# Output stage of an attention and feed-forward block: three low parts move to GpSimd, one stands beside each norm's root

## The chip, the cores and the metric

The kernel is one program that runs on all 8 NeuronCores of one Trainium2 chip. Each core has TensorE (matrix products, with a separate weight load), VectorE, ScalarE, GpSimd and the queues of its DMA engines. The metric is the device time of the slowest core in microseconds; lower is better. The cores don't exchange data: each takes half of one batch entry (512 of 1024 rows).

## The reference

```python
def layernorm(x):                        # no gain, no shift
    return (x - mean(x)) / sqrt(var(x) + 1e-5)

def fp4(x):                              # blocks of 16 along the last axis
    scale = max(max(abs(block)) / 6, 1e-12)
    return round_to_grid(block / scale) * scale      # grid 0 .5 1 1.5 2 3 4 6

def attn(q_in, ctx):                     # 16 heads of 64, 1601 keys
    a = softmax(((q_in @ Wq + bq) (ctx @ Wk + bk)^T) / 8)
    return (a @ (ctx @ Wv + bv)) @ Wo + bo

x = x + attn(layernorm(x), ctx_1024)
z = fp4(layernorm(x))
h = silu(z @ fp4(w_gate)^T) * (z @ fp4(w_up)^T)      # 512 -> 1408
x = x + fp4(h) @ fp4(w_down)^T
```

x is (4, 1024, 512), all in float32.

## The kernel before

The program has four stages, each a block of its own with a barrier of all engines behind it: the projections, the attention, the **output stage** (`project_out`) and the feed-forward stage (`ffn`). The change lies in the output stage alone, and there in `project_out`.

**Two parts.** Products are made at float32 accuracy from two rounded parts of each operand. ScalarE writes the high part (a copy that rounds), and the low part is the original minus the high part. A product is then three matmuls: high by high, high by low, low by high. To transpose, TensorE turns four blocks of 128 x 128 into one of four PSUM banks (`tbank`), ScalarE makes the high part from the bank (line 1325, or 1154 for weights), VectorE the low part (line 1384, or 1159 for weights). Such a turned item holds its bank until its low part is made. GpSimd has no way to PSUM.

**What is turned.** `("o", i)`, eight halves of the attention's output, two for each of the four tiles of 128 rows; `("w", i)`, ten weight items of the first part of the feed-forward layer, of which 0 to 5 are gate and up weights (512 columns) and 6 to 9 are down weights (384 columns); `("x", t)`, the four quantised tiles. GpSimd first multiplies a weight item's packed grid by its scales (`WeightTurner.scale`, line 1137), into a ring of three buffers, so item n waits until item n - 3 is turned.

**Down items** already go another way: ScalarE leaves a full copy of the bank beside the high part (line 1319, into buffers of `first.hidden` that are not yet in use), and GpSimd subtracts (`low_of_down`, line 1241). `by_copy` lists the uses whose bank is free when the copy is made.

**Norm of tile t** (`norm`, on VectorE): add the product and the residual (line 1341), statistics (1343), a one-element memset that lets them settle (1345), aggregate (1346), add the constant to the variance (1348); ScalarE makes the root (line 1328); VectorE takes its reciprocal and refines it in four small steps (`refine`, lines 710 to 718), normalises (1352) and prepares the quantising (`Quantiser.prepare`, lines 93 to 108: block maxima, scale, reciprocal, product by the reciprocal, the power of two for rounding). GpSimd rounds (`Quantiser.round`, lines 116 to 120), for the last tile VectorE itself.

**The order** is written out by hand, one list for TensorE, ScalarE and VectorE; each engine takes its share of it in that sequence:

```python
order = [("o", 0), ("o", 1), ("o", 2), ("o", 3), ("product", 0), ("o", 4), ("o", 5), ("w", 0), ("w", 1), ("norm", 0),
         ("product", 1), ("w", 2), ("w", 3), ("o", 6), ("o", 7), ("norm", 1), ("product", 2), ("w", 4), ("w", 5),
         ("x", 0), ("norm", 2), ("product", 3), ("gate", 0), ("x", 1), ("silu", 0), ("norm", 3), ("w", 6), ("w", 7),
         ("gate", 1), ("silu", 1), ("w", 8), ("w", 9), ("x", 2), ("x", 3)]
```

"product" t (line 1284) makes the attention's output projection of a tile, "gate" t (line 1295) the first gate and up products of a quantised tile, into PSUM banks `obank` 2t and 2t + 1. Gate t therefore needs the turned tile x t with its low part, and the sum of norm 2t + 1, which frees the banks. The silu of a gate (line 1331) and the root need different function tables in ScalarE; their loads are put in by the compiler. GpSimd has an order of its own in its block: weight scalings, the bias sums (line 1233), roundings and the four subtractions for the down weights.

## Time and profile before

| | us |
|---|---|
| median of 3 runs | 690.6 (688.97 to 692.53) |
| the profiled execution | 692.63 |
| its longest core (2), first to last instruction | 690.8 |
| its other cores | 683.7 to 689.6 |
| output stage on core 2, first turning to the barrier | about 521 to 578 |

| engine | busy us of core 2 | share |
|---|---|---|
| TensorE | 630.7 | 91% |
| VectorE | 548.8 | 79% |
| GpSimd | 450.9 | 65% |
| ScalarE | 348.2 | 50% |

The shares are means over four stages with different limits. For a change within one stage the views that count are the timelines of that stage: for each engine its instructions in order of time with their start, duration and the idle time before them. "DVE" is VectorE, "ACT" ScalarE, "POOL" GpSimd, "PE" TensorE. Two rows of one engine may overlap a little, since an instruction starts while the one ahead of it drains. Where a row is merged (x2), its duration covers all of them.

### The profile page before, as it was taken

To read this page: it belongs to the slowest core of one execution; us is meant where nothing else is said; L and a number is where in the kernel's file an instruction comes from. 1 tells how busy PE (TensorE), PEld (TensorE's weight loads), DVE (VectorE), ACT (ScalarE), POOL (GpSimd) and SP (SyncE) were. 2 spreads that over 40 slices of the span, in tenths; PEclk is the share of its full clock that TensorE was granted. 3 is DMA by queue.
4 is the path that set the end of the run, shared out by engine and by line. 5 is a ranking of instruction groups with operands and counts; after the bars stand their busy time and mean duration, and the time that the engine had idled before them with its cause. 6 is when DMAs were issued, how large, how long until landed. Compare 5 with 4: busy or idle time off the path is not lost. (4 is left out here: it accounts for less than half of the span.)

```text
span 690.8 us, 9738 instructions; the slowest of 8 cores (683.7 to 690.8 us)
## 1 busy us (share of the span) xinstructions
PE 630.7 (91%) x3151; PEld 521.0 (75%) x3151; DVE 548.8 (79%) x1007; ACT 348.2 (50%) x636; POOL 450.9 (65%) x394
## 2 busy tenths in 40 slices
PE   4989899879886999999999999999998975899997
PEld 4889788667764777777777777777767864799996
DVE  3399599998865988888888899888746889867675
ACT  4343223232314877777778788777875241222221
POOL 2028486585945987787777787777855565865752
PEclk9999999999998999999999999999998997999999
DMA  7979868679898956566666655654212000000001
GB/s 165 327 255 234 306 223 281 229 237 322 225 250 219 217 126 137 129 131 151 152 152 152 140 124 131 135 131 103 66 58 77 1 0 1 0 1 1 2 1 61
DMA packets 63461, 97.62 MB, mean 141 GB/s; under 512 B 6065, under 2 KB 43058, under 8 KB 63410
## 3 DMA queue, kind: packets, MB, share of 16 engines
q1 hardware_dynamic: 61122, 88.34, 47.8%
q0 software_dynamic: 2288, 8.66, 4.4%
q8 instruction: 25, 0.41, 0.3%
q14 instruction: 26, 0.21, 0.1%
HBM read 63.87 MB, written 32.00 MB: 139 GB/s over the span
## 5 line engine op out<-in xcount | busy, mean ns | idle before, releaser
L846 POOL TENSOR_TENSOR att_acc<-att_acc,att_p_hi 128x512 f32<-128x512 f32 x157 | 202.2, 1288 | 36.6 <-ACT att_p_hi L988 17.8
L988 ACT ACTIVATE att_p_hi<-att_s_bank 128x512 fp32r<-128x512 f32 x208 | 124.9, 601 | 63.0 <-PE att_s_bank L906 57.7
L1021 DVE TENSOR_TENSOR att_p_lo<-att_s_bank,att_p_hi 128x512 fp32r<-128x512 f32 x208 | 140.0, 673 | 13.2 <-ACT att_s_bank L990 12.2
L990 ACT ACTIVATE att_s_bank<-att_s_bank 128x512 f32<-128x512 f32 x208 | 124.8, 600 | 0.0
L240 DVE TENSOR_REDUCE front_pmax<-att_c_bank 128x1 f32<-128x512 f32 x175 | 117.4, 671 | 5.7 <-PE att_c_bank L230 5.7
L465 POOL TENSOR_TENSOR proj_a<-proj_a,proj_magic 128x1024 f32<-128x1024 f32 (+1 forms) x19 | 40.0, 2103 | 67.3 <-DVE proj_magic L657 67.1
L525 PE MATMUL proj_obank<-proj_w_hi,front_arena 128*128 128x512 f32 x208 | 69.0, 409 | 2.1 <-DVE front_stage L688 2.1
L525 PE MATMUL proj_obank<-front_arena,proj_w_hi 128*128 128x384 f32 (+2 forms) x224 | 60.9, 354 | 6.9 <-DVE front_stage L690 6.9
L905 PE MATMUL att_s_bank<-front_arena 128*128 128x512 f32 x143 | 60.2, 421 | 6.2 <-PEq L309 5.9
L906 PE MATMUL att_s_bank<-front_arena 128*128 128x512 f32 x143 | 57.2, 400 | 0.0
L916 PE MATMUL att_o_bank<-att_p_hi,front_arena 128*128 128x512 f32 x143 | 56.8, 398 | 0.0
L926 PE MATMUL att_l_bank<-att_p_lo,front_arena 128*66 128x512 f32 x143 | 54.7, 394 | 0.0
L230 PE MATMUL att_c_bank<-front_arena 128*128 128x512 f32 x115 | 47.1, 411 | 3.5 <-DVE front_nmax_rows L1035 3.3
L525 PEld LDWEIGHTS proj_obank<-proj_w_hi,front_arena 128*128 128x128 f32 x208 | 40.6, 195 | 12.4 <-DVE front_stage L688 2.6
L525 PEld LDWEIGHTS proj_obank<-front_arena,proj_w_hi 128*128 128x128 f32 x224 | 42.8, 198 | 8.4 <-DVE front_arena L611 4.0
L525 PE MATMUL proj_obank<-proj_w_lo,front_arena 128*128 128x512 f32 x104 | 42.3, 407 | 0.0
L588 ACT ACTIVATE front_stage<-proj_obank,proj_bk 128x384 fp32r<-128x384 f32 (+2 forms) x32 | 18.8, 594 | 46.2 <-DMA dram_k_parts<-front_stage 41.1
L525 PE MATMUL proj_obank<-front_arena,proj_w_lo 128*128 128x384 f32 (+2 forms) x112 | 39.3, 351 | 0.0
L905 PEld LDWEIGHTS att_s_bank<-front_arena 128*128 128x128 f32 x143 | 27.4, 192 | 15.7 <-issue 7.3
L586 ACT ACTIVATE front_stage<-proj_obank 128x512 fp32r<-128x512 f32 x26 | 15.1, 597 | 47.6 <-DMA dram_v_parts<-front_stage 30.9
L1471 POOL TENSOR_TENSOR kept_hidden<-kept_hidden,ffn_magic 128x384 f32<-128x384 f32 (+1 forms) x16 | 15.0, 940 | 34.6 <-DVE ffn_magic L1603 34.6
L230 PEld LDWEIGHTS att_c_bank<-front_arena 128*128 128x128 f32 x115 | 22.1, 192 | 18.2 <-DVE front_nmax_rows L1035 7.6
(234 smaller groups left out, 1607.3 us busy)
## 6 DMA issues: line engine op xcount, KB each, us to landing
dram_v_parts<-front_stage SPq DMA_DIRECT2D x26, 512.0 KB, 4.2
front_arena<-dram_k_parts SPq DMA_DIRECT2D x33, 400.5 KB, 6.6
front_arena<-dram_v_parts SPq DMA_DIRECT2D x11, 832.0 KB, 9.4
dram_k_parts<-front_stage SPq DMA_DIRECT2D x16, 384.0 KB, 4.2
proj_a<-in_w_gate_up POOLq DMA_DIRECT2D x11, 512.0 KB, 6.6
front_arena<-dram_q_parts SPq DMA_DIRECT2D x36, 128.0 KB, 7.3
att_val<-dram_v_parts SPq DMA_DIRECT2D x5, 832.0 KB, 8.9
dram_q_parts<-front_stage SPq DMA_DIRECT2D x8, 512.0 KB, 10.4
```

Source lines behind the costliest of these rows:

```text
L230: return nc.tensor.matmul(bank[:], tiles.query_c[:, qt * P:(qt + 1) * P], tiles.key_b[:, c * self.WIDE:(c + 1) * self.WIDE], start=True, s ...
L240: return self.nc.vector.tensor_reduce(self.pmax[h % 2][:, qt, c:c + 1], bank[:], AX.X, ALU.max)
L465: nc.gpsimd.tensor_tensor(slot, slot, mag, ALU.add).then_inc(snapped, 1)
L525: last = nc.tensor.matmul(bank[:, 0:n], lhs, rhs, start=(k == 0 and s == v == 0), stop=(k == DK - 1 and s == 1))
L846: nc.gpsimd.tensor_tensor(acc[h % 2][:], acc[h % 2][:], p_hi[e % HI_RING][:].bitcast(F32), ALU.add).then_inc(summed, 1)
L905: nc.tensor.matmul(bank[:], tiles.key_a[:, keys], tiles.query_a[:], start=True, stop=False)
L906: nc.tensor.matmul(bank[:], tiles.key_b[:, keys], tiles.query_b[:], start=False, stop=True).then_inc(scored, 1)
L916: nc.tensor.matmul(o_bank[h % O_RING][:], heads[h % HEAD_RING].val[:, t, 0:2 * DH], p_hi[e % HI_RING][:], start=(t == 0), stop=(t == KT - ...
L926: nc.tensor.matmul(l_bank[0:ROW, :], heads[h % HEAD_RING].val[:, t, DH:DH + ROW], p_lo[e % LO_RING][:], start=(t == 0), stop=(t == KT - 1) ...
L988: nc.scalar.activation(p_hi[e % HI_RING][:], s_bank[e % S_RING][:], ACT.Exp, scale=DH ** -0.5).then_inc(hi_made, 1)
L990: nc.scalar.activation(s_bank[e % S_RING][:], s_bank[e % S_RING][:], ACT.Exp, scale=DH ** -0.5).then_inc(exped, 1)
L1021: nc.vector.tensor_tensor(p_lo[e % LO_RING][:], s_bank[e % S_RING][:], p_hi[e % HI_RING][:].bitcast(F32), ALU.subtract).then_inc(lo_made, 1)
```

## The change

- The low parts of gate-up items 3, 4 and 5 are made by GpSimd, as those of the down items were: ScalarE leaves a full copy of each in new buffers `full`, and GpSimd subtracts. The three subtractions stand behind the rounding of tile 0 (item 3), and behind the scalings of items 6 and 7 (items 4 and 5). The scaling of item 8 moves from ahead of the rounding of tile 1 to behind it. Gate 0 and gate 1 wait for the three.
- The root is made from the aggregate's variance directly, with the constant 1e-5 as the activation's bias (`eps`, a memset at the start of VectorE's block). The activation waits for two semaphores, `eps_set` and `root_in`. VectorE still adds the constant for its refinement, now behind the release of the root.
- While ScalarE makes the root, VectorE makes one low part: w 1 in norm 0, o 7 in norm 1, x 0 in norm 2, x 1 in norm 3. These leave their former places, ahead of the norm's sum. The refinement has four small instructions after the root instead of five.
- The product of gate and up of the second tile waits for the first subtraction of a down item, whose copy lies in the buffer that it writes.

```diff
     WO_ROWS = KF // WO_PARTS
-    LN = 9
+    LN = 8
+    GIVEN = 3
+    BESIDE_ROOT = [("w", 1), ("o", 7), ("x", 0), ("x", 1)]
 
...
         turner.ident = ident
-        turner.by_copy = {use for use, (kind, i) in enumerate(uses) if kind == "w" and i >= GU}
+        turner.by_copy = {use for use, (kind, i) in enumerate(uses) if kind == "w" and i >= GIVEN}
+        full = [m.sb(f"full{i}", [P, DIM]) for i in range(GU - GIVEN)]
+        eps = m.sb("eps", [P, 1])
         turned, t_hi, t_lo, copied = turner.turned, turner.hi, turner.lo, turner.copied
         w_hi, w_lo, bo_loaded, x_loaded, x_biased = (
             m.sem(n) for n in ("w_hi", "w_lo", "bo_loaded", "x_loaded", "x_biased"))
         made, added, ln_step, root_in, rooted, quant_step, round_step = (
             m.sem(n) for n in ("made", "added", "ln_step", "root_in", "rooted", "quant_step", "round_step"))
-        pool_round, down_lo = m.sem("pool_round"), m.sem("down_lo")
+        pool_round, down_lo, gate_up_lo, eps_set = (m.sem(n) for n in ("pool_round", "down_lo", "gate_up_lo", "eps_set"))
         quantised = [m.sem(f"quantised{t}") for t in range(XT)]
...
 
-        def down_copy(n):
-
-            return first.hidden[1 + n - GU][:, 0:WIDE].rearrange("p (k n) -> p k n", n=P)
+        def copy_of(n):
+
+            place = full[n - GIVEN][:] if n < GU else first.hidden[1 + n - GU][:, 0:WIDE]
+            return place.rearrange("p (k n) -> p k n", n=P)
 
...
 
-            def low_of_down(n):
-                pool.wait_ge(copied, n - GU + 1)
-                nc.gpsimd.tensor_tensor(turner.target(1, items[n]), down_copy(n), turner.target(0, items[n]).bitcast(F32),
-                                        ALU.subtract).then_inc(down_lo, 1)
+            def low_of(n):
+                pool.wait_ge(copied, n - GIVEN + 1)
+                nc.gpsimd.tensor_tensor(turner.target(1, items[n]), copy_of(n), turner.target(0, items[n]).bitcast(F32),
+                                        ALU.subtract).then_inc(gate_up_lo if n < GU else down_lo, 1)
 
...
             round_tile(0)
-            for n in (6, 7, 8):
+            low_of(3)
+            for n in (6, 7):
                 turner.scale(pool, n, items[n])
+            low_of(4)
+            low_of(5)
             round_tile(1)
+            turner.scale(pool, 8, items[8])
             round_tile(2)
-            low_of_down(6)
+            low_of(6)
             turner.scale(pool, 9, items[9])
             for n in (7, 8, 9):
-                low_of_down(n)
+                low_of(n)
 
...
                 pe.wait_ge(t_lo, turner.lo_count(use_of("x", t)))
+                pe.wait_ge(gate_up_lo, GU - GIVEN)
                 pe.wait_ge(added, 2 * t + 2)
...
                     turner.high(act, i, items[i])
-                    if i >= GU:
-                        nc.scalar.activation(down_copy(i), turner.bank(use_of(kind, i), items[i]), ACT.Copy
+                    if i >= GIVEN:
+                        nc.scalar.activation(copy_of(i), turner.bank(use_of(kind, i), items[i]), ACT.Copy
                                              ).then_inc(copied, 1)
...
                 elif kind == "norm":
+                    act.wait_ge(eps_set, 1)
                     act.wait_ge(root_in, i + 1)
-                    nc.scalar.activation(rstd[i][:, 1, :], rstd[i][:, 0, :], ACT.Sqrt).then_inc(rooted, 1)
+                    nc.scalar.activation(rstd[i][:, 1, :], mean_var[:, i, 1:2], ACT.Sqrt, bias=eps[:]).then_inc(rooted, 1)
                 elif kind == "silu":
...
                 nc.vector.memset(settle[:], 0.0).then_inc(ln_step, 1)
-                nc.vector.bn_aggr(mean_var[:, t, :], stats[:, t, :]).then_inc(ln_step, 1)
-                dve.wait_ge(ln_step, at + 3)
-                nc.vector.tensor_scalar(rstd[t][:, 0, :], mean_var[:, t, 1:2], LN_EPS, None, ALU.add).then_inc(root_in, 1)
+                nc.vector.bn_aggr(mean_var[:, t, :], stats[:, t, :]).then_inc(root_in, 1)
                 dve.wait_ge(root_in, t + 1)
+                var, root, inv, step = (rstd[t][:, n, :] for n in range(4))
+                nc.vector.tensor_scalar(var, mean_var[:, t, 1:2], LN_EPS, None, ALU.add).then_inc(ln_step, 1)
+                low(*BESIDE_ROOT[t])
                 dve.wait_ge(rooted, t + 1)
-                refine(dve, nc, rstd[t], ln_step, at + 3)
+                nc.vector.reciprocal(inv, root).then_inc(ln_step, 1)
+                dve.wait_ge(ln_step, at + 4)
+                nc.vector.tensor_scalar(step, var, inv, inv, ALU.mult, ALU.mult).then_inc(ln_step, 1)
+                dve.wait_ge(ln_step, at + 5)
+                nc.vector.tensor_scalar(step, step, -0.5, 1.5, ALU.mult, ALU.add).then_inc(ln_step, 1)
+                dve.wait_ge(ln_step, at + 6)
+                nc.vector.tensor_tensor(rstd[t][:, 4, :], step, inv, ALU.mult).then_inc(ln_step, 1)
+                dve.wait_ge(ln_step, at + 7)
                 nc.vector.tensor_scalar(xq[t], x1[:, t, :], mean_var[:, t, 0:1], rstd[t][:, 4, :], ALU.subtract, ALU.mult
...
 
+            def low(kind, i):
+                if kind == "w":
+                    turner.low(dve, i, items[i])
+                    return
+                use = use_of(kind, i)
+                dve.wait_ge(t_hi, use + 1)
+                if kind == "o" and i >= 4:
+                    dve.wait_ge(made, i // 2 - 1)
+                nc.vector.tensor_tensor(target(1, kind, i), view(use), target(0, kind, i).bitcast(F32), ALU.subtract
+                                        ).then_inc(t_lo, 1)
+
+            nc.vector.memset(eps[:], LN_EPS).then_inc(eps_set, 1)
             for kind, i in order:
                 if kind == "o" and i < WO_PARTS:
                     rows = slice(i * WO_ROWS, (i + 1) * WO_ROWS)
                     dve.wait_ge(w_hi, i + 1)
                     nc.vector.tensor_tensor(w[1][:, rows, :], wo_raw[:, rows, :], w[0][:, rows, :].bitcast(F32),
                                             ALU.subtract).then_inc(w_lo, 1)
-                if kind == "w" and i < GU:
-                    turner.low(dve, i, items[i])
-                elif kind in ("o", "x"):
-                    use = use_of(kind, i)
-                    dve.wait_ge(t_hi, use + 1)
-                    if kind == "o" and i >= 4:
-                        dve.wait_ge(made, i // 2 - 1)
-                    if kind == "x" and i == 2:
-                        for t in range(Hidden.EARLY):
-                            dve.wait_ge(first.gated, t + 1)
-                            dve.wait_ge(first.upped, t + 1)
-                            nc.vector.tensor_tensor(first.hidden[t][:, 0:WIDE], obank[2 * t + 1][:, 0:WIDE],
-                                                    first.silu[t][:, 0:WIDE], ALU.mult).then_inc(first.multiplied, 1)
-                    nc.vector.tensor_tensor(target(1, kind, i), view(use), target(0, kind, i).bitcast(F32), ALU.subtract
-                                            ).then_inc(t_lo, 1)
+                if kind == "x" and i == 2:
+                    for t in range(Hidden.EARLY):
+                        dve.wait_ge(first.gated, t + 1)
+                        dve.wait_ge(first.upped, t + 1)
+                        if t == 1:
+                            dve.wait_ge(down_lo, 1)
+                        nc.vector.tensor_tensor(first.hidden[t][:, 0:WIDE], obank[2 * t + 1][:, 0:WIDE],
+                                                first.silu[t][:, 0:WIDE], ALU.mult).then_inc(first.multiplied, 1)
+                if kind in ("o", "x") or kind == "w" and i < GIVEN:
+                    if (kind, i) not in BESIDE_ROOT:
+                        low(kind, i)
                 elif kind == "norm":
```

**ScalarE, from the high parts of o 4 and o 5 to the root of norm 0.** Before:

```order
L1154 ACTIVATE kept_gate_up_hi<-out_tbank 128x4x128 [waits out_turned] x2
L1328 ACT_TABLE_LOAD
L1328 ACTIVATE out_rstd<-out_rstd 128x1 [waits out_root_in]
L1154 ACTIVATE kept_gate_up_hi<-out_tbank 128x4x128 [waits out_turned] x2
L1325 ACTIVATE out_ot_hi<-out_tbank 128x512 [waits out_made,out_turned] x2
```

Now:

```order
L1154 ACTIVATE kept_gate_up_hi<-out_tbank 128x4x128 [waits out_turned] x2
L1339 ACT_TABLE_LOAD [waits out_root_in]
L1339 ACTIVATE out_rstd<-out_mean_var,out_eps 128x1 [waits out_eps_set]
L1154 ACTIVATE kept_gate_up_hi<-out_tbank 128x4x128 [waits out_turned] x2
L1329 ACTIVATE out_full<-out_tbank 128x512
L1335 ACTIVATE out_ot_hi<-out_tbank 128x512 [waits out_made,out_turned] x2
L1339 ACTIVATE out_rstd<-out_mean_var,out_eps 128x1 [waits out_root_in,out_eps_set]
```

The table load stands at the same place, but now carries the wait for `root_in`, which the activation had; the activation waits for `eps_set`. Item 3 leaves a full copy ahead of o 6 and o 7.

**VectorE, from the end of norm 0 to the root of norm 1.** Before:

```order
L1159 TENSOR_TENSOR kept_gate_up_lo<-out_tbank,kept_gate_up_hi 128x4x128 [waits out_hi] x2
L1384 TENSOR_TENSOR out_ot_lo<-out_tbank,out_ot_hi 128x512 [waits out_made,out_hi] x2
L1341 TENSOR_TENSOR kept_x<-out_obank,kept_x 128x512 [waits out_x_biased,out_made]
L1343 BN_STATS out_stats<-kept_x 128x6 [waits out_added]
L1345 MEMSET out_settle 128x1 [waits out_ln_step]
L1346 BN_AGGR out_mean_var<-out_stats 128x2
L1348 TENSOR_SCALAR out_rstd<-out_mean_var 128x1 [waits out_ln_step]
L710 RECIPROCAL out_rstd<-out_rstd 128x1 [waits out_rooted,out_root_in]
```

Now:

```order
L1159 TENSOR_TENSOR kept_gate_up_lo<-out_tbank,kept_gate_up_hi 128x4x128 [waits out_hi]
L1392 TENSOR_TENSOR out_ot_lo<-out_tbank,out_ot_hi 128x512 [waits out_made,out_hi]
L1352 TENSOR_TENSOR kept_x<-out_obank,kept_x 128x512 [waits out_x_biased,out_made]
L1354 BN_STATS out_stats<-kept_x 128x6 [waits out_added]
L1356 MEMSET out_settle 128x1 [waits out_ln_step]
L1357 BN_AGGR out_mean_var<-out_stats 128x2
L1360 TENSOR_SCALAR out_rstd<-out_mean_var 128x1 [waits out_root_in]
L1392 TENSOR_TENSOR out_ot_lo<-out_tbank,out_ot_hi 128x512 [waits out_made,out_hi]
L1363 RECIPROCAL out_rstd<-out_rstd 128x1 [waits out_rooted]
L1365 TENSOR_SCALAR out_rstd<-out_rstd 128x1 [waits out_ln_step]
```

One low part of a weight (item 3) is gone, and one of o (o 7) has moved behind the small sum at what was line 1348.

**GpSimd, from the rounding of tile 0 to the rounding of tile 1.** Before:

```order
L116 TENSOR_TENSOR kept_o_all<-kept_o_all,out_magic 128x512 [waits out_quant_step]
L118 TENSOR_TENSOR kept_o_all<-kept_o_all,out_magic 128x512 [waits out_pool_round]
L120 TENSOR_TENSOR kept_o_all<-kept_o_all,out_scale 128x512 [waits out_pool_round]
L1137 TENSOR_TENSOR out_scaled<-kept_d_grid,kept_d_scale 128x384 [waits out_turned] x3
L116 TENSOR_TENSOR kept_o_all<-kept_o_all,out_magic 128x512 [waits out_quant_step]
```

Now:

```order
L116 TENSOR_TENSOR kept_o_all<-kept_o_all,out_magic 128x512 [waits out_quant_step]
L118 TENSOR_TENSOR kept_o_all<-kept_o_all,out_magic 128x512 [waits out_pool_round]
L120 TENSOR_TENSOR kept_o_all<-kept_o_all,out_scale 128x512 [waits out_pool_round]
L1246 TENSOR_TENSOR kept_gate_up_lo<-out_full,kept_gate_up_hi 128x4x128 [waits out_copied]
L1137 TENSOR_TENSOR out_scaled<-kept_d_grid,kept_d_scale 128x384 [waits out_turned] x2
L1246 TENSOR_TENSOR kept_gate_up_lo<-out_full,kept_gate_up_hi 128x4x128 [waits out_copied] x2
L116 TENSOR_TENSOR kept_o_all<-kept_o_all,out_magic 128x512 [waits out_quant_step]
```

Where three scalings followed the rounding of tile 0, five instructions stand now, three of them subtractions over 512 columns.

## Rows read from the trace of the kernel before

**Rows 1.** The cores: span of the profiled core, mean granted TensorE clock.
```profile
core 2: 690.8 us, clock 0.965
```

**Rows 2.** Timeline of VectorE, norm 0: start us, duration us, instruction [idle before <-releaser].
```profile
535.03 0.68 DVE L1341 TENSOR_TENSOR kept_x<-out_obank,kept_x 128x512 f32<-128x512 f32 x1
...
536.48 0.18 DVE L1346 BATCH_NORM_AGGREGATE out_mean_var<-out_stats 128x2 f32<-128x6 f32 x1
...
536.69 0.15 DVE L1348 TENSOR_SCALAR out_rstd<-out_mean_var 128x1 f32<-128x1 f32 x1
537.18 0.16 DVE L710 RECIPROCAL out_rstd<-out_rstd 128x1 f32<-128x1 f32 x1 [0.34 <-ACT out_rstd L1328]
...
538.15 0.55 DVE L1352 TENSOR_SCALAR kept_o_all<-kept_x,out_mean_var,out_rstd 128x512 f32<-128x512 f32 x1
...
539.45 0.92 DVE L96 TENSOR_SCALAR out_scale<-out_peak 128x32 f32<-128x32 f32 x1
...
541.01 0.69 DVE L102 TENSOR_TENSOR kept_o_all<-kept_o_all,out_peak 128x512 f32<-128x512 f32 x1
...
542.54 1.28 DVE L1159 TENSOR_TENSOR kept_gate_up_lo<-out_tbank,kept_gate_up_hi 128x512 fp32r<-128x512 f32 x2
```

**Rows 3.** Single lines within the stage: ns min/median/max, first and last start.
```profile
L96 DVE TENSOR_SCALAR out_scale<-out_peak x4: 180/181/922, 539.5 to 569.0; 128x32 f32<-128x32 f32 x4
L102 DVE TENSOR_TENSOR kept_o_all<-kept_o_all,out_peak x4: 691/692/1426, 541.0 to 570.6; 128x512 f32<-128x512 f32 x4
L712 DVE TENSOR_TENSOR out_rstd<-out_rstd x4: 158/160/835, 537.4 to 565.6; 128x1 f32<-128x1 f32 x4
L1352 DVE TENSOR_SCALAR kept_o_all<-kept_x,out_mean_var,out_rstd x4: 545/546/1028, 538.1 to 567.2; 128x512 f32<-128x512 f32 x4
L116 POOL TENSOR_TENSOR kept_o_all<-kept_o_all,out_magic x3: 1266/1267/1295, 542.7 to 561.7; 128x512 f32<-128x512 f32 x3
L1241 POOL TENSOR_TENSOR kept_down_lo<-kept_hidden,kept_down_hi x4: 992/1000/1186, 566.2 to 570.5; 128x384 fp32r<-128x384 f32 x4
```

**Rows 4.** Timeline of VectorE, norm 1 and after norm 2.
```profile
547.29 0.83 DVE L712 TENSOR_TENSOR out_rstd<-out_rstd 128x1 f32<-128x1 f32 x1
...
553.00 1.28 DVE L1159 TENSOR_TENSOR kept_gate_up_lo<-out_tbank,kept_gate_up_hi 128x512 fp32r<-128x512 f32 x2
554.19 0.68 DVE L1384 TENSOR_TENSOR kept_xt_lo<-out_tbank,kept_xt_hi 128x512 fp32r<-128x512 f32 x1
...
562.06 0.69 DVE L1384 TENSOR_TENSOR kept_xt_lo<-out_tbank,kept_xt_hi 128x512 fp32r<-128x512 f32 x1 [0.41 <-ACT kept_xt_hi L1325]
```

**Rows 5.** Timeline of GpSimd around norms 0 and 1.
```profile
539.28 1.06 POOL L1137 TENSOR_TENSOR out_scaled<-kept_gu_grid,kept_gu_scale 128x512 f32<-128x512 bf16 x1 [1.79 <-PE out_tbank L1147]
...
545.45 1.06 POOL L120 TENSOR_TENSOR kept_o_all<-kept_o_all,out_scale 128x512 f32<-128x512 f32 x1
546.47 2.44 POOL L1137 TENSOR_TENSOR out_scaled<-kept_d_grid,kept_d_scale 128x384 f32<-128x384 bf16 x3
```

**Rows 6.** Stretches gate 0, gate 1, slow: TensorE busy second, granted clock third from last.
```profile
554.93:560.79 5.86, 5.86 (x24) 5.83 (x25) 5.03 (x17) 0.20 (x1) 1.92 (x2) 0.71 0.00 0
563.49:567.73 4.24, 4.24 (x24) 4.21 (x25) 3.03 (x10) 4.19 (x8) 3.48 (x4) 1.00 0.00 0
579.05:581.93 2.88, 2.88 (x10) 2.79 (x10) 2.73 (x5) 0.00 (x0) 1.98 (x2) 0.50 0.02 6
```

**Rows 7.** Timeline of TensorE: gate 0's first matmul, and the next stage's first.
```profile
554.93 0.44 PE L1295 MATMUL out_obank<-kept_gate_up_hi,kept_xt_hi 128*128 128x384 f32 x1 [2.17 <-DVE kept_xt_lo L1384]
...
577.95 0.66 PE L1501 MATMUL ffn_gate_bank<-kept_gate_up_hi,kept_xt_hi 128*128 128x384 f32 x1 [1.68 <-PEq L1183]
```

**Rows 8.** Timeline of ScalarE: the table loads ahead of roots, and root 3.
```profile
534.08 1.28 ACT L1328 ACT_TABLE_LOAD   x1
...
563.85 1.28 ACT L1328 ACT_TABLE_LOAD   x1
565.14 0.20 ACT L1328 ACTIVATE out_rstd<-out_rstd 128x1 f32<-128x1 f32 x1
```

## The prediction, made before the changed kernel ran

> **What bounds the kernel now.** I began with the cores: the profiled core 2 is the longest, 690.8 us [rows 1], and the time of that execution is 692.63 us, so 1.8 us lie outside the span and I leave them as they are. The change touches only the output stage, from about 521 to 578 us. Both its neighbours are fenced off by a barrier of all engines, so a microsecond won or lost inside reaches the end as one microsecond, unless the next stage takes it up; nothing in it could, since it starts from the barrier with all its work still to do.
>
> Inside the stage I read VectorE in order of time [rows 2, 4]. From 532.6 us on it runs without a pause except while it waits for a root. It also holds instructions that last far longer than their own kind: the scale step at line 96 takes 0.18 us at its fastest and 0.92 once, line 102 0.69 and 1.43, the one-element product at line 712 0.16 and 0.84, the normalising at line 1352 0.55 and 1.03 [rows 3]. Each long one stands beside a GpSimd instruction and ends about when that one does: line 96 runs from 539.45 to 540.37, GpSimd's scaling from 539.28 to 540.34; line 712 ends at 548.12, where the second of GpSimd's three scalings from 546.47 to 548.91 ends [rows 2, 4, 5]. So a GpSimd instruction here holds back VectorE's two-input instructions on SBUF and its tensor-by-scalar ones, for as long as it runs. The low parts (0.60 us from start to start), which read PSUM, the sums and the reductions are not held. The reader should see in these rows that GpSimd's idle time beside VectorE's quantising steps is not free.
>
> Third, TensorE and ScalarE. TensorE ends its last product at about 552.8 us, idles 2.17 us, starts gate 0 at 554.93, 0.74 us after the low part of x 0 starts, and needs 5.86 us for gate 0 at a mean granted clock of 0.71 where gate 1 needs 4.24 at 1.00 [rows 4, 6, 7]: part of it runs at 1.2 instead of 2.4 GHz after that idle stretch. Only when gate 0 is through does it turn x 1; ScalarE then copies x 1, loads the silu table, makes silu 0, loads the root table (1.28 us) and makes root 3 at 565.14, 4.35 us after gate 0's end at 560.79 [rows 6, 8]. The last norm waits for that root. So the end of the stage hangs on the start of gate 0, and that on the low part of x 0. All I have to find is when that one is made in the new order.
>
> **What is removed and added.** VectorE loses three low parts: 3 x 0.60 = 1.80 us. In each norm the root's wait (0.49 us from the start of the small sum at 536.69 to the reciprocal at 537.18 [rows 2]) goes under a low part, and the refinement has four instructions for five, 0.19 us each. From the start of the aggregate to the normalising it was 0.70 + 0.97 = 1.67 us; now it is 0.21 + about 0.10 for the small sum + 0.60 for the low part + 4 x 0.19, 1.67 again, but with a low part in it. That is 0.60 a norm. GpSimd gets three subtractions; its 384-column one takes 1.00 us and its 512-column steps 1.27 [rows 3], so 1.28 each with the other three instructions between them unchanged. ScalarE gets three copies of about 0.5 us, all while it has nothing else due, and one VectorE memset at the stage's start lies under ScalarE's first copies: nothing for both. VectorE alone would thus gain 1.8 + 4 x 0.6 = 4.2 us. The walk says where they go.
>
> **Norm 0.** The low part of w 1 moves into the norm, so its aggregate starts at 536.48 - 0.60 = 535.88. Here one edit costs. The activation now waits for two things, the constant and the variance, and the order shows that the table load ahead of it takes the wait for the variance. Before, that load ran at 534.08, while nobody needed it [rows 8]. Now it starts at about 536.10 and costs its 1.28 us in the open, the root follows and the reciprocal starts at 537.69 instead of 536.80. The normalising comes to 538.47 (before: 538.15), line 96 to 539.77. GpSimd's scaling still runs from 539.28 to 540.34, as it waits for TensorE alone, and lets line 96 go at the same moment as before. From there on norm 0 is unchanged and the next low part starts at 542.54 [rows 2, 5]. Gain of norm 0: nothing.
> The Trainium skill, in "ScalarE: Activation LUTs", section "What ACT_TABLE_LOAD costs", puts a further drain of some 1.38 us behind each load, 2.66 us in all. The root at 565.14 starts 0.01 us after its load's end here [rows 8], so the trace disagrees; by the page line 96 would miss GpSimd's scaling and norm 0 would end 0.9 us later.
>
> **Norm 1.** Before its sum there are now two low parts (w 2, o 6) and not four: the sum starts at 543.74, 1.20 us earlier. The aggregate starts at 545.19, the low part of o 7 at 545.5, and the one-element product, the first instruction that GpSimd can hold, at 546.7. GpSimd ends the rounding of tile 0 with the step at 545.45 and from 546.47 on has five instructions in a row, where it had three: subtraction, two scalings of 0.81, two subtractions. VectorE gets through one held instruction at each of their ends: the product at 547.77, the normalising from 548.35 to 548.90 (which pushes GpSimd back by 0.3), line 96 at 550.94, line 100 at 552.20. GpSimd is then done at 552.2, and lines 102, 105 and 108 follow freely with 542.54 - 541.01 = 1.53 us [rows 2]. Norm 1 ends at 553.75. Before it was 553.00 [rows 4]. If line 96 just slips in ahead of the fourth instruction the end is 553.71, as lines 100 and 102 then meet the two subtractions. The five instructions end late whichever way they interleave. Of the 1.2 us of lead and 0.6 of norm nothing is left, and 0.75 us is lost.
> The Trainium skill has a rule for this, which speaks against the change: "Advanced Engine Details and Errata", section "VectorE Performance Modes", says that VectorE's second port to SBUF is shared with GpSimd, so that instructions using it block each other. The long rows agree. Without it the sum would be the first rival below.
>
> **Norm 2 and gate 0.** Before, the low part of x 0 stood ahead of the sum of norm 2 and began at 554.19. Now it stands behind sum, statistics, aggregate and small sum: 553.75 + 1.45 (sum to aggregate, 535.03 to 536.48 [rows 2]) + 0.31 = 555.51. So it comes 1.32 us later although VectorE has less to do. Gate 0 starts 0.74 us behind it, at 556.25, and TensorE has idled 3.5 us instead of 2.2. Three low parts by GpSimd are there at 552.2, in time. For gate 0 I take the 5.5 to 5.86 us of before (its slow part ended at about 559.1 by the clock, so a later start meets a little less of it): end at 561.75 to 562.1, 1.0 to 1.3 us late. VectorE's norm 2 meets the third step of GpSimd's rounding and one scaling, ends at about 561.95 (before: 561.65, then idle to 562.06 [rows 4]), and the small work of norm 3 with the low part of x 1 is done by 564.3. Gate 1 waits for this low part and starts at 564.45, nearly 1 us late, which silu 1 doesn't feel: it waits for its table.
>
> **Root 3 and the end.** ScalarE's chain of 4.35 us behind gate 0 is as before, since the variance is there at 563.6, before the root's table is due at about 564.9. Root 3 comes 1.0 to 1.3 us late. Behind it VectorE and GpSimd share the port as before: product, normalising, lines 100 and 102 (1.43 us at its longest [rows 3]) are held by the four subtractions and the scaling, which follow ScalarE's copies and so move with the root. One instruction less in the refinement can spare up to 0.36 us if the normalising comes first. The turning of x 3 and the first matmul behind the barrier (577.95 [rows 7]) follow: they move by +1.1 us, with 0.7 and 1.4 as ends. Sum: 692.63 + 1.1 = 693.7 us for an execution like the profiled one, and 690.6 + 1.1 = **691.7 us** against the median, which lies 2 us under the profiled one.
>
> **Rivals.** (1) The port hardly holds VectorE, and the change does what its words say. For: most steps of norms 0 and 2 run at their short times. Against: the four long rows. The low part of x 0 would come at 552.3, gate 0 would follow the last product at 553.05, without idle time and so at the full clock, 4.2 us. Root 3 would then be held by ScalarE's chain to 561.6 instead of 565.14: -3.5 us, **687.1**. (2) Half of it: the table load is hidden after all (it is issued ahead of its wait) or held instructions slip through at the joints of GpSimd's row. Each is worth 0.6 to 1.5 us at the low part of x 0: -2 to 0 us, **689.6** in the middle. (3) Slower: the longer idle time ahead of gate 0 leaves TensorE at 1.2 GHz through all of gate 0 and gate 1. At that level nine matmuls start in 2.88 us [rows 6] (the tenth counted there began before), 0.32 each instead of 4.24 / 24 = 0.177. Gate 0 takes 24 x 0.32 = 7.7 us, 1.9 more; gate 1 then ends so late that the last two down items and GpSimd's subtractions of them fall on lines 102 to 118 of norm 3, up to 1.3 more: +4.3 us, **694.9**. It decides when the clock doesn't come back within gate 0; before, on this core, it did. (4) That the change doesn't do what it says: the order excludes it for the low parts, and the one piece where it can fail, the wait on the table load, is in the forecast.
>
> **Chances.** Forecast 0.58, rival 2 0.18, rival 1 0.14, rival 3 0.10. A measurement of this kernel tells about 0.5%, 3.5 us, from no change. Rival 1 lies right at that bound, and with the spread of the runs some two thirds of it, and little of rival 2, count as faster: 0.12. Of rival 3 most counts as slower: 0.08. The rest, 0.80, is the same. The range from 687.4 to 694.1 takes in rival 2, half of rival 1 and the forecast with 1.3 us of spread on the upper side.
>
> **What would show it.** Right, if the profile of the changed kernel has: the first root's table load some 2 us later, directly ahead of the root, and VectorE idle 0.8 us before the first reciprocal; long rows of 0.9 to 1.4 us at the product, line 96 and line 100 of norm 1; the low part of x 0 at 555 to 556 us and TensorE idle over 3 us ahead of gate 0; the barrier 1 us later. Wrong, if norm 1's rows are short or gate 0 starts before 554.9 (rival 1 or 2), or if both gates show a granted clock of 0.5 (rival 3).

## The result, and the profile after

The changed kernel takes 693.61 us in the median of 21 runs, beside 690.96 us for the kernel before; the ratio is 1.0027 with a 95% interval of 1.0016 to 1.0038. By the ratio, which compares runs made side by side, that is 0.27% or 1.9 us slower (the medians alone are 2.65 us apart), where the forecast was 1.1 us slower and "the same" within half a per cent. The profiled execution took 691.85 us; its longest core is core 6 with 690.0 us.

The stage starts at another moment on every core and in every run, so from here on times within it are counted from the start of o 4's high part on ScalarE (532.00 in the profile before, 529.74 on core 6 after). Up to that moment the two kernels have the same instructions, but for the one small memset.

VectorE of the changed kernel, core 6, in order of time (start us, duration us), from norm 0 to the last root:

```profile
533.63 0.18 DVE L1357 BATCH_NORM_AGGREGATE out_mean_var<-out_stats 128x2 f32<-128x6 f32 x1
...
533.91 0.68 DVE L1159 TENSOR_TENSOR kept_gate_up_lo<-out_tbank,kept_gate_up_hi 128x512 fp32r<-128x512 f32 x1
535.51 0.16 DVE L1363 RECIPROCAL out_rstd<-out_rstd 128x1 f32<-128x1 f32 x1 [0.91 <-ACT out_rstd L1339]
...
537.70 0.40 DVE L96 TENSOR_SCALAR out_scale<-out_peak 128x32 f32<-128x32 f32 x1
...
540.27 0.68 DVE L1159 TENSOR_TENSOR kept_gate_up_lo<-out_tbank,kept_gate_up_hi 128x512 fp32r<-128x512 f32 x1
...
541.47 0.68 DVE L1352 TENSOR_TENSOR kept_x<-out_obank,kept_x 128x512 f32<-128x512 f32 x1
...
543.21 0.69 DVE L1392 TENSOR_TENSOR out_ot_lo<-out_tbank,out_ot_hi 128x512 fp32r<-128x512 f32 x1
...
544.50 1.00 DVE L1369 TENSOR_TENSOR out_rstd<-out_rstd 128x1 f32<-128x1 f32 x1
545.54 1.03 DVE L1371 TENSOR_SCALAR kept_o_all<-kept_x,out_mean_var,out_rstd 128x512 f32<-128x512 f32 x1
...
547.32 1.23 DVE L96 TENSOR_SCALAR out_scale<-out_peak 128x32 f32<-128x32 f32 x1
...
548.97 0.82 DVE L100 TENSOR_SCALAR out_peak<-out_inv 128x32 f32<-128x32 f32 x1
...
551.36 0.68 DVE L1352 TENSOR_TENSOR kept_x<-out_obank,kept_x 128x512 f32<-128x512 f32 x1
...
553.10 0.68 DVE L1392 TENSOR_TENSOR kept_xt_lo<-out_tbank,kept_xt_hi 128x512 fp32r<-128x512 f32 x1
...
564.37 0.16 DVE L1363 RECIPROCAL out_rstd<-out_rstd 128x1 f32<-128x1 f32 x1 [2.50 <-ACT out_rstd L1339]
```

ScalarE of the same core, the root of norm 0 and the loads ahead of root 3:

```profile
533.88 1.28 ACT L1339 ACT_TABLE_LOAD   x1 [2.08 <-DVE out_mean_var L1357]
535.18 0.29 ACT L1339 ACTIVATE out_rstd<-out_mean_var,out_eps 128x1 f32<-128x1 f32 x1
...
562.75 1.28 ACT L1339 ACT_TABLE_LOAD   x1
564.04 0.29 ACT L1339 ACTIVATE out_rstd<-out_mean_var,out_eps 128x1 f32<-128x1 f32 x1
```

GpSimd of the same core, from the scaling beside norm 0 to the rounding of tile 1:

```profile
537.01 1.06 POOL L1137 TENSOR_TENSOR out_scaled<-kept_gu_grid,kept_gu_scale 128x512 f32<-128x512 bf16 x1 [1.76 <-PE out_tbank L1147]
...
543.18 1.06 POOL L120 TENSOR_TENSOR kept_o_all<-kept_o_all,out_scale 128x512 f32<-128x512 f32 x1
544.20 1.28 POOL L1246 TENSOR_TENSOR kept_gate_up_lo<-out_full,kept_gate_up_hi 128x512 fp32r<-128x512 f32 x1
545.45 1.82 POOL L1137 TENSOR_TENSOR out_scaled<-kept_d_grid,kept_d_scale 128x384 f32<-128x384 bf16 x2
547.23 2.53 POOL L1246 TENSOR_TENSOR kept_gate_up_lo<-out_full,kept_gate_up_hi 128x512 fp32r<-128x512 f32 x2
551.52 1.26 POOL L116 TENSOR_TENSOR kept_o_all<-kept_o_all,out_magic 128x512 f32<-128x512 f32 x1 [1.77 <-DVE out_magic L108]
```

TensorE of the same core, gate 0's first matmul and the next stage's first:

```profile
553.83 0.44 PE L1305 MATMUL out_obank<-kept_gate_up_hi,kept_xt_hi 128*128 128x384 f32 x1 [3.35 <-DVE kept_xt_lo L1392]
...
576.94 0.66 PE L1528 MATMUL ffn_gate_bank<-kept_gate_up_hi,kept_xt_hi 128*128 128x384 f32 x1 [1.68 <-PEq L1185]
```

Gate 0 as a stretch (TensorE busy second, granted clock third from last), on core 6 and then on core 4:

```profile
553.83:559.69 5.86, 5.86 (x24) 5.83 (x25) 5.48 (x13) 0.00 (x0) 2.23 (x4) 0.71 0.00 0
```

```profile
551.68:558.78 7.10, 7.10 (x25) 7.07 (x25) 6.64 (x16) 0.00 (x0) 3.45 (x4) 0.56 0.00 0
```

What the reader is to see. In norm 0 the table load of 533.88 has become the end of a 2.08 us wait for VectorE and is paid in the open: the reciprocal at 535.51 waited 0.91 us, where it waited 0.34 before [rows 2]. Line 96 at 537.70 is held to the end of GpSimd's scaling (537.01 + 1.06) and the next low part starts at 540.27, 10.53 us after the anchor, as before (542.54 - 532.00 = 10.54 [rows 2]). Norm 1 starts its sum 1.20 us earlier than before, and then the product of 0.16 us takes 1.00, the normalising 1.03 for 0.55, line 96 1.23 for 0.18 and line 100 0.82 for 0.18. GpSimd has its five instructions between 544.20 and 549.76 meanwhile: the product, line 96 and line 100 end within 0.04 us of the end of the first, fourth and fifth of them, and the normalising 0.28 us after the end of the second. Norm 1 ends at 551.36, 21.62 after the anchor; before it was 21.00 [rows 4]. The low part of x 0 starts at 553.10, 1.17 us later than before, and TensorE has idled 3.35 us when gate 0 starts, against 2.17 [rows 7]. VectorE then waits 2.50 us for root 3, which waited for gate 0.

Means over the eight cores of each profile, in us after the anchor, read from the timelines of all cores; "gate 0 on" is its start, "long" the time from its first matmul to its 24th:

| kernel | x 0 low | gate 0 on | long | root 3 | next stage | ratio to before (95%) |
|---|---|---|---|---|---|---|
| before | 22.19 | 22.92 | 5.25 | 32.81 | 45.85 | 1 |
| changed | 23.36 | 24.10 | 6.06 | 34.69 | 47.59 | 1.0027 (1.0016 to 1.0038) |
| the same, later run (e10) | 23.38 | 24.11 | 6.36 | 34.99 | 47.90 | 1.0034 (1.0017 to 1.005) |
| e1 load free | 22.75 | 23.49 | 4.68 | 32.69 | 45.27 | 1.0004 (0.9989 to 1.0019) |
| e2 x 0 first | 21.63 | 22.37 | 4.10 | 32.79 | 45.04 | 0.9983 (0.9968 to 0.9997) |
| e3 short subtractions | 21.07 | 21.81 | 4.10 | 30.47 | 43.16 | 0.9961 (0.9947 to 0.9976) |
| e4 before + GpSimd | 22.70 | 23.43 | 5.19 | 33.48 | 46.81 | 1.002 (1.0007 to 1.0033) |
| e5 filler matmuls | 23.37 | 24.11 | 4.10 | 32.77 | 45.38 | 0.998 (0.9961 to 0.9999) |
| e6 e1 and e2 | 21.01 | 21.74 | 4.10 | 30.82 | 43.90 | 0.998 (0.9966 to 0.9994) |
| e7 e6, scalings later | 19.76 | 20.59 | 4.01 | 30.19 | 43.04 | 0.9955 (0.994 to 0.997) |
| e8 e6, low parts on VectorE | 20.89 | 21.63 | 4.11 | 30.26 | 42.97 | 0.9957 (0.994 to 0.9973) |
| e9 e8, scalings later | 19.81 | 20.58 | 4.07 | 29.25 | 42.19 | 0.994 (0.9919 to 0.996) |

In the profiled execution of e6 the clock of half the cores was disturbed, so its means are those of cores 2 to 5 alone. "Long" runs from start to start, so it leaves out the last matmul: core 2 before has 5.69 by it, where rows 6 have 5.86. A row's x 0 low and gate 0's start agree between the cores within 0.07 us; what differs between cores is how long gate 0 takes. The change moved the next stage's start by 47.59 - 45.85 = 1.74 us and the whole stage, from its first turning, by 1.9: 56.87 before, 58.80 after. The ratio is that of the whole execution, whose time the slowest core sets.

### The profile page after: what moved, and what is told of

It is laid out like the page before. It is cut to its first block and busy times, and to the rows that moved or that the text cites. A ratio compares the mean times of both kernels' runs of the same rounds, so it can differ in the third digit from the quotient of the medians.

```text
span 690.0 us, 9738 instructions; the slowest of 8 cores (685.0 to 690.0 us)
## 1 busy us (share of the span) xinstructions
PE 629.8 (91%) x3151; PEld 520.7 (75%) x3151; DVE 550.0 (80%) x1001; ACT 350.2 (51%) x639; POOL 455.1 (66%) x397
```

## The experiments

**e1: the table load alone.** On the changed kernel:

```diff
         def _(act):
+            act.wait_ge(eps_set, 1)
             for kind, i in order:
...
-                    act.wait_ge(eps_set, 1)
                     act.wait_ge(root_in, i + 1)
```

> The changed kernel, with ScalarE waiting for the constant at the start of its block, so that the root's table load no longer carries a wait. Theory (GpSimd's instructions hold VectorE's two-input ones on the shared port, and the low part of x 0 now stands behind norm 2's sum): the load runs ahead of its root and VectorE's 0.9 us pause in norm 0 goes, but GpSimd's scaling then holds line 100 instead of line 96, so norm 0 ends only 0.6 us earlier. The low part of x 0, gate 0 and the stage's end come 0.6 us earlier than in the changed kernel: about +1.3 us against before. Rival (no hold worth speaking of, the loss is the exposed load and the place of x 0): the whole pause of 0.9 us comes back at the stage's end.

The low part of x 0 came 0.61 us earlier, as the theory has it: the 0.9 us pause is gone, but the port gives back only two thirds. The end, though, came 2.3 us earlier, which neither had. Gate 0 took 4.1 us on five cores and 5.5 to 5.7 on three; in the changed kernel no core was under 5.5. The five reached the next stage at 44.5 us, the three at 46.5, so TensorE's clock was worth more here than the wait itself. That the 0.6 us of idle time decided over it isn't shown: the kernel before idles less, 2.17 us for 2.75, and ran gate 0 slowly on six cores. The clock became a suspect, and e5 tests it by itself.

**e2: the place of x 0's low part.** On the changed kernel:

```diff
-    BESIDE_ROOT = [("w", 1), ("o", 7), ("x", 0), ("x", 1)]
+    BESIDE_ROOT = [("w", 1), ("o", 7), None, ("x", 1)]
...
-                low(*BESIDE_ROOT[t])
+                if BESIDE_ROOT[t]:
+                    low(*BESIDE_ROOT[t])
```

> The changed kernel, with the low part of x 0 back ahead of norm 2's sum; norm 2 then has no low part beside its root. Theory: gate 0 starts 1.75 us earlier than in the changed kernel, and root 3 and the stage's end come 1.2 to 1.75 us earlier, as the root's table is then due about when norm 3's variance is there: +0.2 to +0.7 us against before. Rival (VectorE's row of work alone sets the end): VectorE has the same work plus 0.3 us of root wait, so the end moves by 0 to +0.3 us against the changed kernel.

The low part of x 0 came 1.73 us earlier and gate 0 ran in 4.10 us on all cores. Root 3 came 1.9 us earlier and the end 2.6 us, more than was expected, and the kernel is now a little faster than before. The rival falls: VectorE had as much to do, and more root wait, and yet the end moved. Root 3 is no longer held by gate 0 but by its own table load, which starts only when norm 3's variance is there.

**e3: short subtractions.** On the changed kernel, `low_of` of a gate-up item covers one block of four, and most of three low parts is left out. The other blocks are cleared at the stage's start, and gate 0's wait counts the clearings too:

```diff
-                nc.gpsimd.tensor_tensor(turner.target(1, items[n]), copy_of(n), turner.target(0, items[n]).bitcast(F32),
+                k = slice(0, 1 if n < GU else 3)
+                nc.gpsimd.tensor_tensor(turner.target(1, items[n])[:, k, :], copy_of(n)[:, k, :],
+                                        turner.target(0, items[n])[:, k, :].bitcast(F32),
...
+            for n in range(GIVEN, GU):
+                nc.gpsimd.memset(turner.target(1, items[n])[:, 1:4, :].bitcast(F32), 0.0).then_inc(gate_up_lo, 1)
...
-                pe.wait_ge(gate_up_lo, GU - GIVEN)
+                pe.wait_ge(gate_up_lo, 2 * (GU - GIVEN))
```

> The changed kernel, with GpSimd's three gate-up subtractions cut to one of their four blocks of 128 columns (the other three are cleared at the stage's start, while GpSimd waits for x), so most of three low parts is left out. Theory: GpSimd's row of five instructions behind the rounding of tile 0 shrinks from 5.5 to 2.7 us, VectorE's held instructions in norm 1 lose about 2.5 us, the low part of x 0 comes 2.6 us earlier than in the changed kernel and the stage ends 2.0 to 2.6 us earlier, below the kernel before. Rival (no hold): nothing waits for these subtractions, so the end stays within 0.3 us of the changed kernel.

VectorE of core 2 in norm 1, and GpSimd beside it:

```profile
547.52 0.17 DVE L1373 TENSOR_TENSOR out_rstd<-out_rstd 128x1 f32<-128x1 f32 x1
547.73 1.03 DVE L1375 TENSOR_SCALAR kept_o_all<-kept_x,out_mean_var,out_rstd 128x512 f32<-128x512 f32 x1
...
549.52 0.40 DVE L96 TENSOR_SCALAR out_scale<-out_peak 128x32 f32<-128x32 f32 x1
...
550.34 0.18 DVE L100 TENSOR_SCALAR out_peak<-out_inv 128x32 f32<-128x32 f32 x1
...
552.08 0.68 DVE L1356 TENSOR_TENSOR kept_x<-out_obank,kept_x 128x512 f32<-128x512 f32 x1
```

```profile
547.22 0.46 POOL L1247 TENSOR_TENSOR kept_gate_up_lo<-out_full,kept_gate_up_hi 128x128 fp32r<-128x128 f32 x1
547.63 1.83 POOL L1137 TENSOR_TENSOR out_scaled<-kept_d_grid,kept_d_scale 128x384 f32<-128x384 bf16 x2
549.42 0.88 POOL L1247 TENSOR_TENSOR kept_gate_up_lo<-out_full,kept_gate_up_hi 128x128 fp32r<-128x128 f32 x2
```

The same instructions of VectorE stand here in the same order; only GpSimd's are shorter (0.46 us for 1.28). The product is at its 0.17 us and line 100 at its 0.18; the normalising and line 96 are still held, the latter for 0.40 instead of 1.23. Norm 1 takes 7.59 us from its sum to norm 2's instead of 9.90. The low part of x 0 is 2.29 us earlier (expected: 2.6) and the end 4.4 us, where 2.0 to 2.6 were expected: gate 0 now keeps the full clock on all cores. No engine was kept waiting by the subtractions in the changed kernel: they were through at 549.76, gate 0 started at 553.83, and GpSimd itself then waited 1.77 us for VectorE. That leaves the hold as the cause of norm 1's length. The rival falls.

**e4: the hold alone, on the kernel before.**

```diff
+        spare_out = [m.sb(f"spare_out{i}", [P, DIM]) for i in range(3)]
...
+            def idle_sub(n):
+                nc.gpsimd.tensor_tensor(spare_out[n][:], bo_all[:], bo_all[:], ALU.subtract).then_inc(spare, 1)
...
             round_tile(0)
-            for n in (6, 7, 8):
+            idle_sub(0)
+            for n in (6, 7):
                 turner.scale(pool, n, items[n])
+            idle_sub(1)
+            idle_sub(2)
             round_tile(1)
+            turner.scale(pool, 8, items[8])
```

> The kernel before, plus three GpSimd subtractions of 128x512 into spare buffers that nobody reads, at the places that the change gives them, and the scaling of item 8 moved behind the rounding of tile 1 as in the change; nothing else. Theory: the five GpSimd instructions in norm 1 hold VectorE until about 552.2 us in the profile's time of before, norm 1 ends 0.75 us later, and so do the low part of x 0 and the stage's end: +0.75 us. Rival (no hold): no engine waits for them, 0.0 us.

GpSimd of core 6 in norm 1, and two held rows of VectorE beside it, which take 0.16 and 0.55 us when they are free:

```profile
546.93 1.04 POOL L1242 TENSOR_TENSOR out_spare_out<-out_bo_all 128x512 f32<-128x512 f32 x1
547.92 1.64 POOL L1137 TENSOR_TENSOR out_scaled<-kept_d_grid,kept_d_scale 128x384 f32<-128x384 bf16 x2
549.52 2.22 POOL L1242 TENSOR_TENSOR out_spare_out<-out_bo_all 128x512 f32<-128x512 f32 x2
```

```profile
549.00 0.58 DVE L718 TENSOR_TENSOR out_rstd<-out_rstd 128x1 f32<-128x1 f32 x1
549.62 1.23 DVE L1361 TENSOR_SCALAR kept_o_all<-kept_x,out_mean_var,out_rstd 128x512 f32<-128x512 f32 x1
```

The low part of x 0 came 0.51 us later, not 0.75. The subtraction of a tile from itself takes 1.04 us where that of the change takes 1.28, 3 x 0.24 = 0.7 us less in the row; a shorter hold was to be expected, though the figures don't match one for one. The end came 0.96 us later and the ratio is 1.002. So three instructions whose results nobody reads, with the scaling of item 8 moved beside them, cost about half of what the change costs at the next stage's start. This cost isn't the clock's: gate 0 took 5.19 us in the mean, as long as before.

**e5: TensorE kept busy.** On the changed kernel, ahead of gate 0:

```diff
+                if t == 0:
+                    pe.wait_ge(added, 1)
+                    for n in range(12):
+                        nc.tensor.matmul(obank[0][:], ot[1][0][:, n % KF, :], w[0][:, n % KF, :], start=True, stop=True)
                 pe.wait_ge(t_lo, turner.lo_count(use_of("x", t)))
```

> The changed kernel, plus 12 matmuls of 512 columns on TensorE between product 3 and gate 0, into the bank that gate 0 overwrites, so that TensorE works through most of its 3.3 us of idle time there; no engine waits for them. Theory (the part of the loss that the forecast undersized is TensorE's clock in gate 0): gate 0 starts when it did but takes 4.1 us on all cores instead of 5.6 to 6.9, root 3 comes about 1.9 us earlier in the mean over the cores, and so does the end: within 0.2 us of before. Rival (the length of gate 0 doesn't depend on what TensorE did ahead of it): no change against the changed kernel, or 0.1 us slower.

TensorE of core 0: the twelve in one row, and gate 0 as a stretch.

```profile
551.33 2.88 PE L1302 MATMUL out_obank<-out_w_hi,out_ot_hi 128*128 128x512 f32 x12
```

```profile
554.86:559.14 4.28, 4.28 (x24) 4.25 (x25) 3.96 (x10) 0.00 (x0) 2.20 (x3) 1.00 0.00 0
```

Gate 0 starts 24.11 us after the anchor, as in the changed kernel, and takes 4.10 us on every core at a granted clock of 1.00. Root 3 comes 1.92 us earlier in the mean (34.69 to 32.77), the end 2.2 us, and the kernel is no slower than before. Root 3 is now held by its own table load, as in e2. So filling the idle time takes away as much as the change had lost. It doesn't split that loss, since the kernel before had part of the slow clock too (5.25 us in the mean), and no run has the filler on it. The low part of x 0 is still as late as in the changed kernel. The slow clock moved on rather than vanished: gate 1 ran at 0.70 to 0.73 on six of the eight cores, where the changed kernel had it at 1.00 on all. Here that cost nothing that shows: the six reach the next stage at 45.1 to 45.5 us, the other two at 45.5.

**e6: e1 and e2 together.**

> The changed kernel with both earlier edits: the constant awaited at the start of ScalarE's block, and the low part of x 0 ahead of norm 2's sum. Theory: the low part of x 0 comes 2.35 us earlier than in the changed kernel, gate 0 runs at the full clock, and the root's table is no longer loaded in the open ahead of root 3: another 1.3 to 1.5 us against the run with x 0 first alone. The end comes about 2.2 us ahead of before (0.9965 to 0.9975). Rival (the two edits remove the same wait): it is no more than 0.6 us faster than the run with x 0 first alone.

The low part of x 0 is 2.35 us earlier than in the changed kernel, root 3 2.0 us earlier than in e2, the next stage 1.1. The ratio of 0.998 is no better than e2's 0.9983; its interval includes the 0.9975 expected. At the low part of x 0 the two edits add up (0.61 + 1.73 us); at the next stage's start they don't, as either brings back the full clock (2.3 and 2.6 us alone, 3.7 together). Whether e6 is faster than e2, the times don't tell.

**e7: scalings of items 6 and 7 behind the rounding of tile 1**, on e6:

```diff
             low_of(3)
-            for n in (6, 7):
-                turner.scale(pool, n, items[n])
             low_of(4)
             low_of(5)
             round_tile(1)
-            turner.scale(pool, 8, items[8])
+            for n in (6, 7, 8):
+                turner.scale(pool, n, items[n])
```

> As the run with both edits, with GpSimd's scalings of items 6 and 7 moved out of norm 1, behind the rounding of tile 1, beside that of item 8: three instructions stand in norm 1 instead of five. Theory: VectorE's held instructions in norm 1 lose 1.0 to 1.6 us, the low part of x 0 comes that much earlier, gate 0 follows product 3 without idle time; norm 2 is held longer instead, by up to 1.2 us, so the end gains 0 to 0.8 us over the run with both edits. Rival (the hold only moves from norm 1 to norm 2): the same end within 0.3 us.

The low part of x 0 gains 1.25 us, gate 0 follows product 3 at once, and norm 2 gives back 0.6: the next stage starts 0.9 us earlier than in e6. Expected were 0 to 0.8; the rival, the same end within 0.3 us, falls by the profile.

**e8: the low parts of items 3 to 5 back on VectorE**, on e6:

```diff
-    GIVEN = 3
+    GIVEN = 6
...
-                pe.wait_ge(gate_up_lo, GU - GIVEN)
...
-            low_of(3)
-            for n in (6, 7):
+            for n in (6, 7, 8):
                 turner.scale(pool, n, items[n])
-            low_of(4)
-            low_of(5)
             round_tile(1)
-            turner.scale(pool, 8, items[8])
```

> As the run with both edits, but with the low parts of items 3 to 5 made by VectorE from the banks as before, so that GpSimd and ScalarE do what they did before: only the part of the change beside the roots is left. Theory: VectorE has 1.8 us more of low parts, but GpSimd holds it for three instructions in norm 1 instead of five, so the low part of x 0 comes 0.2 to 0.5 us later than in the run with both edits and the end 0 to 0.5 us later. Rival (the low parts moved to GpSimd are worth their 1.8 us): the end comes 1.8 us later.

VectorE makes three more low parts, 1.8 us, and the low part of x 0 is 0.12 us earlier than in e6, the next stage 0.9 us. My theory had 0 to 0.5 us later, the rival 1.8 us later. Besides norm 1 it is norm 2 that gains: 6.54 us from its sum to norm 3's instead of 7.54 in e6. Norm 2's product and normalising in e6 (core 3), and what GpSimd does beside them:

```profile
549.39 0.68 DVE L1370 TENSOR_TENSOR out_rstd<-out_rstd 128x1 f32<-128x1 f32 x1
550.11 1.03 DVE L1372 TENSOR_SCALAR kept_o_all<-kept_x,out_mean_var,out_rstd 128x512 f32<-128x512 f32 x1
```

```profile
548.99 1.06 POOL L120 TENSOR_TENSOR kept_o_all<-kept_o_all,out_scale 128x512 f32<-128x512 f32 x1
550.01 0.84 POOL L1137 TENSOR_TENSOR out_scaled<-kept_d_grid,kept_d_scale 128x384 f32<-128x384 bf16 x1
```

In e8 the two take 0.16 and 0.55 us, which is the whole 1.0 us. Half of it (0.52) was the product's, beside the third step of the rounding: in e8 two low parts stand between norm 1 and norm 2, and the rounding is over before the product comes. The other half (0.48) was the normalising's, beside item 8's scaling, which now stands ahead of the rounding. This is read from the rows; neither was tried by itself, nor was the third difference, ScalarE's three copies, which are gone too. By the profile, moving the low parts to GpSimd costs more here than it relieves; the intervals of the two ratios overlap.

**e9: GpSimd idle in norm 1**, on e8, with all three scalings behind the rounding of tile 1:

```diff
-            for n in (6, 7, 8):
-                turner.scale(pool, n, items[n])
             round_tile(1)
+            for n in (6, 7, 8):
+                turner.scale(pool, n, items[n])
```

> As the run in which VectorE makes all six gate-up low parts, with GpSimd's scalings of items 6, 7 and 8 moved behind the rounding of tile 1: after the rounding of tile 0 GpSimd has nothing to do in norm 1. Theory: VectorE's two held instructions there lose 1.2 to 1.3 us, the low part of x 0 comes about 1.3 us earlier (19.6 us after the first high part of o 4, instead of 20.9), gate 0 follows product 3 without idle time at 20.6; the three scalings hold norm 2 instead, so the end gains 0 to 0.8 us: 0.9945 to 0.9957 of before. Rival (the hold only moves from norm 1 to norm 2): no gain over that run.

VectorE of core 6 in norm 1, and GpSimd, which has nothing to do between the two rows:

```profile
545.71 0.16 DVE L1365 TENSOR_TENSOR out_rstd<-out_rstd 128x1 f32<-128x1 f32 x1
545.91 0.55 DVE L1367 TENSOR_SCALAR kept_o_all<-kept_x,out_mean_var,out_rstd 128x512 f32<-128x512 f32 x1
...
547.21 0.18 DVE L96 TENSOR_SCALAR out_scale<-out_peak 128x32 f32<-128x32 f32 x1
...
550.75 0.68 DVE L1388 TENSOR_TENSOR kept_xt_lo<-out_tbank,kept_xt_hi 128x512 fp32r<-128x512 f32 x1
```

```profile
543.82 1.06 POOL L120 TENSOR_TENSOR kept_o_all<-kept_o_all,out_scale 128x512 f32<-128x512 f32 x1
549.72 1.30 POOL L116 TENSOR_TENSOR kept_o_all<-kept_o_all,out_magic 128x512 f32<-128x512 f32 x1 [4.84 <-DVE out_magic L108]
```

No row of norm 1 is held. The low part of x 0 is 1.08 us earlier than in e8 (expected: about 1.3), gate 0 follows product 3 at once, norm 2 gives back 0.6, and the next stage starts 0.8 us earlier. The ratio of 0.994 (0.9919 to 0.996) is the lowest of all, about 4 us faster than the kernel before (0.006 x 690.96), and just under the 0.9945 to 0.9957 expected; that e9 is faster than e7 and e8 is shown by the profile, while the intervals overlap.

**e10: the changed kernel again**, beside e9.

> The changed kernel once more, beside the run ahead of it on the same chip: 1.002 to 1.003 of before; gate 0 takes 5.6 to 6.9 us on every core, the low part of x 0 starts 23.4 us after the first high part of o 4.

1.0034, with gate 0 at 5.7 us on three cores and at 6.6 to 6.9 on five: a little more than expected, within the interval of the first.

## Why the prediction was right, and where it was off

**Norm 0: right.** The table load in the open cost VectorE its pause and norm 0 nothing at its end: 10.53 us for 10.54. What it had cost was the 0.6 us that the low part beside the root would have brought; e1 has them.

**Norm 1: right.** Expected end 21.75 us after the anchor, measured 21.62; the held instructions are the ones named, product, normalising, lines 96 and 100. The branch was the first of the two: line 96 met the fourth instruction. e3 and e4 show the cause by itself, from both sides. The 1.2 us of lead and more went into the held instructions. The Trainium skill's rule on the shared port ("Advanced Engine Details and Errata", section "VectorE Performance Modes") held. Its sentence speaks of VectorE's two-port instructions, and its table has tensor_tensor without such a mode; the product is a tensor_tensor and was held too, 1.00 us for 0.16, so here the measurement goes further than the sentence.

**The low part of x 0: right.** Expected 1.32 us late, measured 1.17. e2 shows that this place, behind the sum, is worth 1.73 us.

**Gate 0: the step that was too small.** I took 5.5 to 5.86 us for it, since it had taken 5.86 on the core that I read, and read that core alone. The others in the profile before tell more: two of eight ran gate 0 at the full clock in 4.1 us. In the changed kernel none does, and three take 6.6 to 6.9 us at a mean clock of 0.55 to 0.59. The mean goes from 5.25 to 6.06 us, 0.8 us that the sum lacked. With it, 1.17 + 0.81 = 2.0 us; root 3 came 1.9 us late. The reason that I gave for the short end of the term fails as well. I let the slow stretch end where it had ended before, so that a later gate 0 would meet less of it. On core 2 it ended 28.4 us after the anchor, before at 27.2, so it moved with gate 0, and on the three slowest cores at 29.5 to 30.3. That was rival 3, in part and on some cores: the length that it named, 7.7 us, was reached on none, and gate 1 ran at the full clock on all.

**Root 3 and the end: right where gate 0 took as long as on the core that the forecast was made from.** On core 6 root 3 came at 34.30 and the next stage at 47.20 us, 1.16 and 1.25 us later than on core 2 before; expected were 1.0 to 1.3, and 1.1. Like with like, the cores with a gate 0 of 5.5 to 5.7 us go from 45.89 (six) to 47.18 (five), 1.3 us. The three slow cores are at 48.26 and bring the shift of the mean to 1.74. The two fast cores of the kernel before count for little there: their root 3 came at 32.0 instead of 33.1, but they reached the next stage at 45.4 and 46.1, the latter with gate 1 at a clock of 0.70. So a length of gate 0 reaches the end only if nothing behind it takes it up. The four-instruction refinement spared nothing, as line 96 to 102 met GpSimd's subtractions again.

**The rivals.** Rival 1 (-3.5 us, the port hardly holds) fell with the long rows of norm 1, and with e3 and e4. Rival 2 needed a hidden table load or held instructions that slip through; the load was in the open, and the four instructions were held. The 4.2 us that VectorE alone was to gain went into longer instructions, later places and waits.

**Left open.** The filler was not tried on the kernel before, and neither were the later scalings of e7 and e9; so how much of e9's gain needs the work beside the roots isn't shown. How the hold and the clock share the change's 1.9 us isn't either, since a shorter hold also shortened the idle time ahead of gate 0. The first turning to the anchor took 0.2 us longer in the mean (11.0 to 11.2 us). On some cores, two of eight before, four after, GpSimd's first sum with the bias starts just ahead of VectorE's last low part of the output weights, which then takes 1.7 to 2.3 us instead of 1.21; that sum waits for x's arrival from memory. Whether the change has a part in it was not tried; other runs have it on one to six cores.

## What to carry to other kernels

An engine that shares a port with the one you relieve is no free helper: count each of its instructions as an instruction of the other, too, if held ones stand beside it, and put its work where the other reads PSUM or has slack. e9 cleared norm 1 of it and reached the next stage 3.7 us earlier than the kernel before. Ask of each moved step who waits for it: the low part of x 0 was the one that TensorE waited for, and "hidden beside the root" meant 1.7 us later. Look at which instruction carries a wait: one more semaphore on the root moved its wait for the variance to the table load ahead of it. And where a clock has two levels, read all cores before a length is carried over.

## What was not expected of the hardware

The length of gate 0 varied between the cores of one profile, though TensorE had idled equally long ahead of it on all of them:

| TensorE idle ahead of gate 0 | run | gate 0, us (cores) |
|---|---|---|
| 0 to 1.6 us | e2, e3, e7, e8, e9, and e5 with the filler | 4.0 to 4.1 (all) |
| 2.17 us | before | 4.1 (two), 5.6 to 5.7 (six) |
| 2.68 us | e4 | 4.1 (three), 5.4 to 5.7 (four), 6.9 (one) |
| 2.75 us | e1 | 4.1 (five), 5.5 to 5.7 (three) |
| 3.36 us | the changed kernel, two profiles | 5.6 to 5.7 (eight), 6.6 to 6.9 (eight) |

The same idle time gives two or three lengths, and a shorter one isn't always better: one core's length is not a number to forecast with. Where gate 0 kept the full clock, gate 1 often lost it, as on all eight cores of e2 (0.57 to 0.72).

Two smaller ones: a one-element VectorE instruction with two per-partition scalars takes 0.27 us where one with constants takes 0.15, so that the refinement of four is only 0.08 us shorter than that of five; and ScalarE's root with the constant from memory takes 0.29 us for 0.20.
